# Four-layer kernel: silus, pooled steps, zero-padded rows and paired carries in the scan; order of two sums in the combining stage

**Trace summary.** How to read it: one execution, slowest core, us unless ns; L and a number is a source line. 1 busy time by engine, 2 the same in 40 slices (tenths; PEclk the granted TensorE clock), 3 DMA queues, 4 the chain that set the end, 5 groups by cost and what they waited for, 6 DMA issues and landing times. The chain is left out here.

```text
span 9571.1 us, 146569 instructions
## 1 busy us (share of the span) xinstructions
PE 8598.3 (90%) x39122; PEld 5471.8 (57%) x39122; DVE 7460.1 (78%) x8582; ACT 5642.2 (59%) x10464; POOL 6861.0 (72%) x3316
## 2 busy tenths in 40 slices
PE   8999998978989989899998898998989989899778
PEld 2774676645555555555555555555555555555557
DVE  7005201239999999999999999999999999999965
ACT  1222122346766777767777667776777776777653
POOL 0000000129999999999999999999999999999941
PEclk9999999988888898889888888888889888888899
DMA  0000001433444344434334443343433444344342
GB/s 25 13 13 27 9 13 32 138 107 117 123 122 123 120 121 124 122 121 123 121 121 123 123 121 120 122 123 121 123 120 121 123 122 123 120 120 124 111 150 67
DMA packets 610448, 984.76 MB, mean 103 GB/s; under 512 B 60275, under 2 KB 245591, under 8 KB 600423
## 3 DMA queue, kind: packets, MB, share of 16 engines
q1 hardware_dynamic: 600471, 908.49, 29.6%
q0 software_dynamic: 9216, 67.11, 3.8%
HBM read 811.79 MB, written 96.47 MB: 95 GB/s over the span
## 5 line engine op out<-in xcount | busy, mean ns | idle before, releaser
L1372 POOL TENSOR_TENSOR mm_hc<-mm_h,mm_c 128x1024 f32<-128x1024 f32 x2048 | 4819.2, 2379 | 222.7 <-DVE mm_h L1320 194.7
L1320 DVE TENSOR_TENSOR_SCAN mm_h<-mm_da,mm_carry,mm_p_q 128x512 f32<-128x512 f32 x2816 | 3443.0, 1264 | 0.0
L1073 PE MATMUL mm_p_y<-mm_ident,mm_hc 128*128 128x128 f32 x16384 | 2524.9, 304 | 5.3 <-POOL mm_hc L1372 5.3
L1073 PEld LDWEIGHTS mm_p_y<-mm_ident,mm_hc 128*128 128x128 f32 x16384 | 2066.9, 156 | 644.2 <-issue 559.6
L1301 DVE TENSOR_TENSOR mm_p_q<-mm_du,mm_p_q 128x512 f32<-128x512 f32 x2816 | 1791.4, 682 | 213.3 <-PE mm_p_q L1054 115.2
L1205 ACT ACTIVATE mm_da<-mm_dt,mm_a 128x512 f32<-128x512 f32 x2816 | 1872.0, 714 | 30.4 <-DMA mm_dt<-mm_sp_e 20.2
L1313 DVE TENSOR_TENSOR_SCAN mm_h<-mm_p_q,mm_carry,mm_bu 128x512 f32<-128x512 f32 x1280 | 1561.9, 1262 | 164.3 <-POOL mm_bu L1363 103.6
L1363 POOL TENSOR_TENSOR mm_bu<-mm_du,mm_b 128x1024 f32<-128x1024 f32 x640 | 1512.2, 2363 | 3.2 <-DMA mm_b<-bc 3.2
L1211 ACT ACTIVATE mm_carry<-mm_h,mm_keep_now 128x2 f32<-128x2 f32 x2047 | 597.3, 292 | 1219.2 <-DVE mm_h L1320 879.5
L1054 PE MATMUL mm_p_q<-mm_parts,mm_pick 48*128 48x512 bf16 x1408 | 593.6, 422 | 578.8 <-DVE mm_h L1320 411.4
L1193 ACT ACTIVATE mm_p_q<-mm_dt,mm_a 128x512 f32<-128x512 f32 x1280 | 857.2, 680 | 268.9 <-DVE mm_p_q L1301 268.5
(11 more groups left out here) (232 smaller groups left out, 9432.1 us busy)
## 6 DMA issues: line engine op xcount, KB each, us to landing
mm_c<-bc SPq DMA_DIRECT2D x2048, 256.0 KB, 3.2
mm_b<-bc SPq DMA_DIRECT2D x640, 256.0 KB, 3.5
mm_dt<-mm_sp_e POOLq DMA_DIRECT2D x64, 1024.0 KB, 7.8
xn<-fc_xn SPq DMA_DIRECT2D x256, 128.0 KB, 2.1
mm_xn<-xn SPq DMA_DIRECT2D x64, 512.0 KB, 4.4
mix<-mm_out SPq DMA_DIRECT2D x128, 256.0 KB, 3.6
co_xo<-mix SPq DMA_DIRECT2D x128, 256.0 KB, 2.8
at_xT<-in_xT SPq DMA_DIRECT2D x4, 2048.0 KB, 10.4
```

The lines of the kernel that those rows point to most:

```text
L1073: mm = nc.tensor.matmul(y_block(tb, j), hc[:, k % HB, j, tb * P:(tb + 1) * P], ident_sb[:, :], is_transpose=True, start=False, stop=(k % N ...
L1320: nc.vector.tensor_tensor_scan(h[:, k % 4, j, :], da[:, k % 4, j, :], p_q[:, slot(p, k, j), :], carry[:, p, k, j:j + 1], ALU.mult, ALU.add ...
L1372: nc.gpsimd.tensor_tensor(hc[:, k % HB, :, :], h[:, k % 4, :, :], c_sb[:, k % CRING:k % CRING + 1, :].broadcast_to([P, 2, T]), ALU.mult).t ...
```

**Old kernel.**

| | before |
|---|---|
| measured, median of 3 (lowest to highest) | 9580.48 us (9578.88 to 9583.94) |
| the profiled execution's own time | 9573.12 us |
| its span | 9571.1 us |
| PE, DVE, ACT, POOL busy in the span | 90%, 78%, 59%, 72% |
| mean granted TensorE clock | 0.902 |

**Computes.**

```python
dt = softplus(dt_r @ W_dt.T + b_dt); A = -exp(A_log)
def step(state, inp):
    dA = exp(dt_t[:, :, None] * A)
    state = dA * state + dt_t[:, :, None] * B_t[:, None, :] * u_t[:, :, None]
    y = einsum('bin,bn->bi', state, C_t)
_, ys = scan(step, state0, xs)
y = (ys + hs * Dp) * silu(gate)          # hs = silu(conv(...)): u in the kernel
mixed = y @ W_out.T
# per order: h = x + mixed, rmsnorm(h); then
o = (out[0] + out[1][:, :, ::-1] + out[2][:, ::-1] + out[3][:, ::-1, ::-1]) / 4
return layernorm(o, ln_w, ln_b)
```

**Change tried.** In the scan layer, the silu of the gate moves from step 12, where it stood right behind the silu of u, to step 5. GpSimd's ten steps are other ones. The arrays behind the products with 48 or 16 rows are filled with zeros to 128 or 112 rows, and those products now contract over all of them. ScalarE copies the last states of two steps in one instruction. Two turned products stand a step earlier, and four of the five dt steps of GpSimd stand at other steps. In the combining stage, GpSimd adds the first order's residual for the tile two ahead in front of the present tile's product with the weight, and no longer behind it.

```diff
@@ -774,11 +774,11 @@
 
     PIECES = {g: at for g, at in ([(HS0 + i, (i, 1)) for i in range(4)] + [(CONV0 + i, (4 + 2 * i, 2)) for i in range(4)]
                                   + [(YT2, (12, 1)), (YT2 + 1, (13, 1)), (XP, (14, 2)), (OUT0, (16, 2)), (OUT1, (18, 1))]
-                                  + [(DT0 + i, (19 + i, 1)) for i in range(4)] + [(YT0, (23, 1)), (YT0 + 1, (24, 1))]
+                                  + [(DT0 + i, (19 + i, 1)) for i in range(4)] + [(YT0, (22, 1)), (YT0 + 1, (23, 1))]
                                   + [(GATE0 + i, (25 + i, 1)) for i in range(TB)])}
     PROLOGUE = [g for g in PIECES if g not in OLD and g not in OWN]
     CRING, BRING = 4, 2
-    POOLED = (2, 4, 7, 9, 12, 18, 20, 23, 25, 28)
+    POOLED = (2, 5, 9, 12, 16, 18, 21, 23, 25, 28)
     OWNED = STEPS - len(POOLED)
     SLOTS = 4
     USES = [(k, role) for k in range(STEPS) for role in ((0, 1) if k in POOLED else ("spread", 0, 1))]
@@ -800,8 +800,8 @@
         return (0 if at >= 0 else -1,) + USES[at]
 
     SPLIT_AT = (18, 19)
-    SILU_AT, LN_AT, READ_AT = 12, 24, 3
-    DT_STEPS = (25, 27, 28, 29, 30)
+    SILU_AT, SILU_GATE_AT, LN_AT, READ_AT = 12, 5, 24, 3
+    DT_STEPS = (25, 28, 29, 30, 31)
     AHEAD, CARRY_LAG = 3, 1
     SPREAD_AHEAD = 1
     HB, Y_LAG = 4, 3
@@ -837,12 +837,12 @@
         alog, a_sb = m.sb("alog", [P, IB * NS]), m.sb("a", [P, IB * NS])
         ident_sb, keep_sb = m.sb("ident", [P, P]), m.sb("keep", [P, NC + 1])
         keep_now = m.sb("keep_now", [P, 2])
-        pick_sb = m.sb("pick", [BR, NS, P], BF16)
+        pick_sb = m.sb("pick", [P, NS, P], BF16)
         xn_sb = m.sb("xn", [P, 2, KC, T])
         hs = m.sb("hs", [P, IB, TAPS - 1 + T])
         u, gate = m.sb("u", [P, 2, IB, T]), m.sb("gate", [P, 2, TB, I])
-        hi, mid, parts = m.sb("hi", [BR, T], BF16), m.sb("mid", [BR, T], BF16), m.sb("parts", [BR, 2, T], BF16)
-        minus = m.sb("minus", [BR, 2, BCR + RK], BF16)
+        hi, mid, parts = m.sb("hi", [P, T], BF16), m.sb("mid", [P, T], BF16), m.sb("parts", [P, 2, T], BF16)
+        minus = m.sb("minus", [P, 2, BCR + RK], BF16)
         rest = m.sb("rest", [BCR + RK, T])
         sp_e = m.sb("sp_e", [P, IB, T])
         dt, du = m.sb("dt", [P, 2, IB, T]), m.sb("du", [P, 2, IB, T])
@@ -906,9 +906,9 @@
             for dst, src in LOADS:
                 sl = tuple(slice(None) for _ in src.shape)
                 sp.dma_start(dst[sl], src).then_inc(s_w, 16)
-            sp.dma_start(w_dt[BCR:BCR + RK, :], w_dtT).then_inc(s_w, 16)
-
-            sp.dma_start(du[0:BR, 0, :, :].rearrange("p a n -> p (a n)"), pick[:, :, :].rearrange("p a n -> p (a n)")
+            sp.dma_start(w_dt[0:BCR + RK, :], w_dtT).then_inc(s_w, 16)
+
+            sp.dma_start(du[:, 0, :, :].rearrange("p a n -> p (a n)"), pick[:, :, :].rearrange("p a n -> p (a n)")
                          ).then_inc(s_w, 16)
             for i in range(2):
                 sp.sem_inc(s_st[i], 16)
@@ -975,7 +975,7 @@
         @block.tensor
         def _(pe):
             pe.wait_ge(s_w, 16 * NLOADS)
-            pe.wait_ge(s_taps, IB * TAPS + 3 + IB)
+            pe.wait_ge(s_taps, IB * TAPS + 9 + IB)
 
             def wait_bank(c, g, first=False, last=False):
 
@@ -1027,7 +1027,7 @@
                 if g == DT0:
                     pe.wait_ge(s_wkf, count(c, XP) + 1)
                 cb = g - DT0
-                return [(w, w_dt[BCR:BCR + RK, cb * P:(cb + 1) * P], rest[BCR:BCR + RK, :], True, True)]
+                return [(w, w_dt[0:BCR + RK, cb * P:(cb + 1) * P], rest[:, :], True, True)]
 
             def piece(c, pn, half, g, i, n, first=False, last=False):
 
@@ -1135,7 +1135,7 @@
                     if c is not None:
                         act.wait_ge(s_bc, c * 16 + 16)
                     nc.scalar.copy(rest[C0:BCR + RK, :], p_w[C0:BCR + RK, BANK[g], :]).then_inc(s_wkf, 1)
-                    nc.scalar.copy(hi[:, :], p_w[0:BR, BANK[g], :]).then_inc(s_hi, 1)
+                    nc.scalar.copy(hi[0:BR, :], p_w[0:BR, BANK[g], :]).then_inc(s_hi, 1)
                 else:
                     cb = g - DT0
                     if cb == 0 and c is not None:
@@ -1152,9 +1152,9 @@
                 act.wait_ge(s_sub, (0 if c is None else c * 2 + 2) + i + 1)
                 w = p_w[0:BR, BANK[XP], :]
                 if i == 0:
-                    nc.scalar.copy(mid[:, :], w).then_inc(s_hi, 1)
+                    nc.scalar.copy(mid[0:BR, :], w).then_inc(s_hi, 1)
                 else:
-                    nc.scalar.copy(parts[:, pn, :], w).then_inc(s_parts, 1)
+                    nc.scalar.copy(parts[0:BR, pn, :], w).then_inc(s_parts, 1)
 
             def empty_output(c, g, n):
 
@@ -1207,11 +1207,14 @@
 
             def carry_on(c, p, k):
 
+                if k % 2 == 0:
+                    return
                 act.wait_ge(s_scan, (c * STEPS + k) * 2 + 4)
-                nc.scalar.activation(carry[:, 1 - p, k, :], h[:, k % 4, :, T - 1], ACT.Copy,
-                                     scale=keep_now[:, 1 - p:2 - p]).then_inc(s_carry, 1)
-
-            act.wait_ge(s_taps, IB * TAPS + 5 + IB)
+                at = (k - 1) % 4
+                nc.scalar.activation(carry[:, 1 - p, k - 1:k + 1, :], h[:, at:at + 2, :, T - 1], ACT.Copy,
+                                     scale=keep_now[:, 1 - p:2 - p]).then_inc(s_carry, 2)
+
+            act.wait_ge(s_taps, IB * TAPS + 9 + IB)
             for g in PROLOGUE:
                 empty(None, 0, g)
                 if g == YT2 - 1:
@@ -1255,11 +1258,11 @@
                         decay(c, p, k + AHEAD)
                     elif not last:
                         decay(c + 1, 1 - p, k + AHEAD - STEPS)
-                    if k == SILU_AT:
-                        if not last:
-                            silu_u(c, 1 - p)
+                    if k == SILU_GATE_AT:
                         silu_gate(c, p)
                     if not last:
+                        if k == SILU_AT:
+                            silu_u(c, 1 - p)
                         if k == LN_AT:
                             softplus_exp(c, IB - 1)
                             softplus_ln(c)
@@ -1277,14 +1280,16 @@
             for i in range(IB * TAPS):
                 nc.vector.tensor_scalar(taps[:, i, :], ident_sb[:, :], cw[:, i:i + 1], None, ALU.mult).then_inc(s_taps, 1)
             nc.vector.tensor_copy(pick_sb[:, :, :].rearrange("p a n -> p (a n)"),
-                                  du[0:BR, 0, :, :].rearrange("p a n -> p (a n)")).then_inc(s_taps, 1)
+                                  du[:, 0, :, :].rearrange("p a n -> p (a n)")).then_inc(s_taps, 1)
             for i in range(IB):
                 nc.vector.tensor_scalar(diag_d[:, i, :], ident_sb[:, :], d_sb[:, i:i + 1], None, ALU.mult).then_inc(s_taps, 1)
             for i in range(2):
-                nc.vector.tensor_scalar(minus[:, i, :], ident_sb[0:BR, 0:BCR + RK], ab_sb[0:BR, i:i + 1], None, ALU.mult).then_inc(s_taps, 1)
+                nc.vector.tensor_scalar(minus[:, i, :], ident_sb[:, 0:BCR + RK], ab_sb[:, i:i + 1], None, ALU.mult).then_inc(s_taps, 1)
             nc.vector.memset(hs[:, :, 0:TAPS - 1], 0.0).then_inc(s_taps, 1)
             nc.vector.memset(carry[:, 0, :, :], 0.0).then_inc(s_taps, 1)
-            dve.wait_ge(s_taps, IB * TAPS + 5 + IB)
+            for zeros in (hi[:, :], mid[:, :], parts[:, :, :], rest[0:C0, :]):
+                nc.vector.memset(zeros, 0.0).then_inc(s_taps, 1)
+            dve.wait_ge(s_taps, IB * TAPS + 9 + IB)
             dve.sem_inc(s_scan, 2)
             dve.sem_inc(s_yev, 1)
             dve.sem_inc(s_carry, STEPS)
@@ -1644,10 +1649,10 @@
                                             lb_sb[:, :], ALU.add).then_inc(s_x2, 1)
 
                 def body(n, r, quarter, s):
+                    if inside(n, 0, 2):
+                        add_residual(n + 2, (r + 2) % 4, quarter + (r + 2) // 4)
                     pool.wait_ge(s_acc, n * 4 + 20)
                     nc.gpsimd.tensor_tensor(y[:, r, :], acc[:, r, :], wf4[:, :], ALU.mult).then_inc(s_y, 1)
-                    if inside(n, 0, 2):
-                        add_residual(n + 2, (r + 2) % 4, quarter + (r + 2) // 4)
                     if inside(n, 2, 0):
                         shifted(n + -2, (r - 2) % 4)
 
@@ -1895,7 +1900,8 @@
     def by_block(v):
         return v.reshape(IB, P, -1).transpose(1, 0, 2).reshape(P, -1)
 
-    d["w_inT"], d["w_dtT"], d["w_outT"] = m["W_in"].T, m["W_dt"].T, m["W_out"].T
+    d["w_inT"], d["w_outT"] = m["W_in"].T, m["W_out"].T
+    d["w_dtT"] = np.concatenate([np.zeros((RK + 5 * NS, I), np.float32), m["W_dt"].T], 0)
     d["conv_w"], d["conv_b"] = by_block(m["conv_w"]), by_block(m["conv_b"])
     wx = m["W_x"].T
     wb, wc = wx[:, RK:RK + NS], wx[:, RK + NS:]
@@ -1903,7 +1909,8 @@
     d["b_dt"], d["a_log"], d["d_skip"] = by_block(m["b_dt"]), by_block(m["A_log"]), by_block(m["Dp"])
     copy = np.arange(P)[:, None] // NS
```

(3 more changed lines are left out.)

**Outcome.** New time over old: 0.9642, so faster.

| | before | after |
|---|---|---|
| measured, median of 4 (lowest to highest) | 9582.21 us (9578.88 to 9584.41) | 9238.06 us (9235.32 to 9245.66) |
| ratio to before | | 0.9642, 95% interval 0.9626 to 0.9659 |
| span of the profiled execution | 9571.1 us | 9234.2 us |
| mean granted TensorE clock | 0.902 | 0.949 |
| scan, first product with B to start of the last gating | 6989 us (2103.2 to 9092.2) | 6734 us (2103.0 to 8836.6) |

The two stages account for the spans' difference of 337 us: 255 us in the scan, 82 us in combining. Attention, the Fourier units and whitening kept their times.

A forecast was written before the change was run, and what follows sets the result against it. The prediction took VectorE to bound the scan, with GpSimd close behind, and TensorE to limit combining after the change. From 9,580 us it took 140 for the scan and 45 for combining, giving 9,395 us, range 9,300 to 9,500.

The forecast's parts named there:

- which engine sets the pace, and the waits: Scan: VectorE sets the pace, busy 954 of 1,000 us; it waits for the spread, GpSimd's product with B and ScalarE's decays.
- full rows raise the clock: Scan: full rows and a clock above the granted 0.88 could bring TensorE's spread earlier, against 1.8 us a chunk of waiting.
- the later dt steps take away GpSimd's stall: Scan: starting GpSimd's dt product later removes its wait for the DMA, 42.8 us in 2,000 us or 2.3 us a chunk.
- only half of VectorE's waits would go: Scan: GpSimd's 103 busy us lie close to VectorE's 104, so 2.2 us a chunk is saved, about 140 us over 64.
- reading each wait as the price of the engine it names: Scan, VectorE's waits a chunk: 1.8 us for TensorE's spread, 1.5 for GpSimd's product with B, 0.9 for ScalarE's decays.
- The sum of 4.2 us: Scan: VectorE's waits a chunk for TensorE, GpSimd and ScalarE together, out of some 5 us idle.
- TensorE's floor in combining: Combining: TensorE then limits at 3.7 us a tile of 5.1 now, so half of VectorE's 94.3 us goes, about 45 us.
- silus and the ten steps: Scan: silus apart and half as many carries free ScalarE (0.9 us a chunk); ten steps at gaps of two to four help GpSimd.

**Why the prediction was too small.**

**Main cause.** In the scan, two engines were late by turns, and the change mended both. TensorE's granted clock fell to half at products of 16 rows, so that the product that spreads B over the partitions came late; GpSimd stood still some 2.4 us in each of 64 chunks for a DMA of dt, so that its product with B came late. With these two edits alone on the kernel before, it took 9363.93 us, 214 us less. In combining, the one sum that was moved to the front took the kernel before to 9494.64 us, 84 us less. The change as a whole measured 9238.06 us.

**Right: which engine sets the pace, and the waits.** VectorE bounded the scan, and the waits for the spread, the product with B and ScalarE's decays were the time to be had: 115.2, 103.6 and 59.6 us over the scan before, 39.1, 30.0 and 1.1 us after. No scan became shorter (1,264 ns before and after).

**Right: full rows raise the clock.** The mean clock of the scan rose from 0.88 to 0.95. With only the filled rows contracted again, it fell back (0.88 over the scan and 0.902 over the kernel, as before) and the time was 9402.53 us. What the engine did before the fall: among 16-row products it was recorded busy 4.44 of 5.00 us in the stretch ahead and 5.00 in the one in which it fell, and stood at 1.2 GHz right behind; with 112 rows it was recorded busy only 3.25 and 4.24 of 5.00 us and stayed at 2.4 GHz. Other falls follow idling (1.74 of 5.00 us busy before, 2.35 after), and padding did not take them away. The Trainium skill, "TensorE: Matmul & The Clock Gate" (section Part 1: The HAM clock gate), says that a hardware block sets the clock by how busy TensorE has recently been. The falls behind idling agree with that. At the 16-row products the trace agrees only if busy is not read as the profile's busy share, which was the higher in the case that fell; the measurement decides.

**Right: the later dt steps take away GpSimd's stall.** GpSimd waited 156.3 us for dt's DMA before and 6.2 us after, at 64 chunks and at one. With the old dt steps in the changed kernel, 148.3 us of it came back, and the time was 9437.28 us.

**Wrong: only half of VectorE's waits would go, 2.2 us a chunk or 140 us.** This is the step that failed. VectorE's waits were read as 4.2 us a chunk (half of that is 2.1), and the reason for the halving was that GpSimd's 103 busy us a chunk lie so close to VectorE's 104 that waits must come back. They hardly did, and the scan gained 255 us: a chunk became 4.0 us shorter (109.2 to 105.2 us), and leaving out the start-up wait, a quarter of the four largest VectorE waits before (295.7 to 70.2 us) was left and not half. Both engines ran at 98 to 99% busy, 988 and 981 of 1,000 us. That two engines are nearly equally loaded did not keep them from both being filled. In the code each may run some steps ahead of the other through rings of buffers; that this is the reason was not tried.

**Misleading: reading each wait as the price of the engine it names.** The sum of 4.2 us was close to the gain of 4.0, since the change mends both engines, but its shares were not prices. Undone alone in the changed kernel, the full rows gave back 164 us and the later dt steps 199 us, 363 together, more than the 255 us that the whole scan gained. With one of the two mended, VectorE waits mainly for the other: with TensorE slow, 188.9 us for the spread and 0.8 us for the product with B (and some 38 us for GpSimd's du, the start of the scan left aside); with GpSimd stalled, 2.9 and 237.2 us. So the rows of the waits before, 1.8 us a chunk for TensorE and 1.5 for GpSimd, named the last of two late engines, and each is below what its engine costs once the other is in time: 2.6 us a chunk for TensorE (164 / 64) and 3.1 for GpSimd (199 / 64).

**Wrong: TensorE's floor in combining.** The prediction took half of VectorE's 94.3 us of waits for the root, 45 us, because TensorE would then limit at 3.7 us a tile, of 5.1 us a tile before. Both figures were off. The stage before ran at 273 / 64 = 4.3 us a tile. The 3.7 came from the busy times of two groups of matmuls, 121.3 and 114.9 us, added. The groups overlap: they add to 236 us, while the stage's own row, with the column sums in it, shows TensorE busy 205.5 us before and 189.6 us after. After the change the stage ran at 196 / 64 = 3.1 us a tile, TensorE and VectorE each being busy 189 us or more, with VectorE's wait for the root down from 94.3 to 11.6 us, of which 11.0 us is a single wait. The mechanism (GpSimd's first sum behind a product that needs the whole tile's sum) was right, and the term was mis-sized: 82 us in the trace and not 45. The moved sum alone, in the kernel before, saved 84 us.

**Small: silus and the ten steps.** With the gate's silu back at step 12 the kernel took 9246.83 us, 9 us more, and with GpSimd's ten steps at their old places 9272.49 us, 34 us more. With only the full rows and the later dt steps in the kernel before, ScalarE kept both silus together, and its decays still held VectorE up by only 27.7 us, from 59.6. The gate's own silu needs table loads: in 2,000 us the loads ahead of the decays and the gate's silu rose from 37 to 76. The Trainium skill, "ScalarE: Activation LUTs" (section What ACT_TABLE_LOAD costs), gives about 1,283 ns for the load itself, and the trace agrees with 1,283 ns. ScalarE was busy 728 of 1,000 us after the change, and with half as many loads ahead of the decays and the gate's silu (38 in 2,000 us, with the silu back at step 12) the kernel was not faster: the loads cost nothing that can be seen.

**What stays open.** The three groups of short products were undone together; the trace puts the fall of the clock at the 16-row ones, but the 48-row ones were not tried apart. Why the clock falls there is not shown. The paired carries and the turned products were not tried alone; 344 - 214 - 84 = 46 us are left for them, the ten steps and the silus. Nor was either of rows and dt steps put alone into the kernel before: that they are coupled rests on undoing each in the changed kernel, beside both together in the kernel before.

**What to carry to other kernels.**

When waits of one engine are shared out among two suppliers, don't discount them because the suppliers are close to full: price mending both together, and mending one alone at much less: here 255 us for all, and 55 to 86 with either left out. Where a floor is worked out from groups of instructions, take the engine's busy time of the stretch, as groups of matmuls can overlap (236 us in two groups here, 205.5 us of the engine). And an instruction that waits for a DMA belongs as far behind its issue as the DMA takes, where its engine has other work for that time: one step later was worth 199 us here, with TensorE in time.

**What the runs showed of the hardware beyond what was expected.**

A busy TensorE lost its clock on products of few rows: 1.00, then 0.57 and 0.50 granted, with 4.44, 5.00 and 5.00 of 5.00 us recorded busy. Zeros in the missing rows cost nothing to multiply (1.02 us a pair of 112-row products, against 1.09 us for 16 rows at full clock) and kept the clock. With the short products put back into the changed kernel, the half-speed stretch behind them fell just where VectorE needed the spread, and VectorE stood idle for 1.89 of 5 us in one chunk's stretch (4450 to 4455 us). VectorE and GpSimd, at 98% and more side by side, kept their durations: 1,264 ns a scan before and after, 2,379 and 2,387 ns a product with C.
